# The low half of the hidden activations, moved from VectorE to GpSimd for 17 expert passes

## Chip, cores and metric

One Trainium2 chip, one core. The metric is device time in microseconds (us) of one launch. Before the change: median 723.32 us of 3 runs (722.53 to 726.41).

## What is computed

The input `x` is 16 sequences of 128 tokens, 256 wide (2048 rows). Four blocks are added to it in turn, each behind a layer norm:

1. attention 0 with 16 heads over a context,
2. eight experts, all of them applied to every token and weighted by a router (`h = silu(x Wg) * (x Wu)`, then `h Wd`, hidden width 256),
3. attention 1 with one head and a mask,
4. a top-1 switch layer with eight experts of hidden width 1024 and a capacity of 256 rows.

```python
gate = jnp.einsum('btd,edi->beti', x, Wg)
up = jnp.einsum('btd,edi->beti', x, Wu)
h = jax.nn.silu(gate) * up
e_out = jnp.einsum('beti,eid->betd', h, Wd)
out = jnp.einsum('bte,betd->btd', weights, e_out)
```

## The kernel before

Products of the first three blocks are kept accurate by splitting each operand into a high half, which is the value rounded to the matmul type, and a low half, which is the value less its high half. `product` (L1621) then issues three matmuls for each of two 128-row chunks: high by high, high by low, low by high.

**Expert passes.** Tokens are taken in four groups of 512 (`G`), and each group goes through eight experts, so there are 32 passes n = 0 to 31. A pass has two halves m = 0, 1 of 128 hidden units. For each half TensorE runs `gate_up` (L1762, twelve matmuls of 512 columns into the banks GA and UP), ScalarE runs `silu` (L625), VectorE multiplies (`h_mult`, L1106, recorded at L1110), ScalarE makes the high half (`h_high`, L632, recorded at L637), and VectorE subtracts to get the low half (`h_low`, L1112, recorded at L1115). TensorE's `down` (L1780) follows in two halves of twelve matmuls of 256 columns, and VectorE adds them into `x_all` (`accumulate`, L1117, recorded at L1126). TensorE's `product` has its matmuls at L1626, whatever they multiply.

**Steps.** The order of the work is written out by hand, once for each engine, as a loop over steps b. From b = 4 on, step b has the attention-0 work of one sequence and two passes, fa = 2(b - 4) - 1 and fb = 2(b - 4). So step 8 has the passes 7 and 8, and step 16, the last, has 23 and 24. Passes 25 to 31 are written out after the loop, among the work of attention 1. In the steps 8, 12 and 16 a group of tokens ends: the router's logits and `distance` (L1166) are made there, TensorE takes `x1_transpose` (L1754) ahead of `gate_up(fb, 0)`, and it waits for VectorE's `norm1` (L1084, whose one-column steps are at L1090 to L1095). In the steps 9 and 13 VectorE also computes the routing weights: `zones` (L1176) between `h_mult(fa, 0)` and `h_low(fa, 0)`, `two_best` (L1185) after `h_mult(fa, 1)`, `expert_weights` (L1190) after `norm1`; its small steps are at L1143 to L1147 and L1178 to L1200. `down(fa - 1, ...)` waits for them through `accumulate`. In odd steps up to 11, `k_low` (L1028, recorded at L1031) comes behind `h_low(fb, 0)`, and TensorE's `xn_transpose` waits for it.

**GpSimd's queue.** In a step b it has `diagonals(2b + 1)` (L2212, a 128x1024 product), in odd steps up to 11 `ctx0_low` (L2199), `x_with_bias(b)` (L2252), `diagonals(2b + 2)` and, in odd steps up to 11, `k_masks` (L2203). Until step 7 it also splits the expert weights (`split_parts`, L2220). After the loop, in this order, come the split of the second attention's weights, the low half of its context, and a bias:

```python
            pool.tensor_copy(wa[0][:, 0:3, :, :], wa1_raw).then_inc(s_wa1_hi, 1)
            pool.wait_ge(s_wa1_hi, 1)
            pool.tensor_tensor(wa[1][:, 0:3, :, :], wa1_raw, wa[0][:, 0:3, :, :], ALU.subtract).then_inc(s_wa1_lo, 1)
...
            ctx_low(0)
            value_bias(0)
```

These are L2303, L2305, L2314 and L2327. TensorE's first work behind step 16 is `gate_up(25, 0)` and then `k1_project(0)` (L1942), which waits for both low halves (`s_wa1_lo` and `c3_lo`) before it issues twelve matmuls of 512 columns.

**Semaphores.** `hh` counts the high halves, `hl` the low halves. `silu(n, m)` waits for the low half of two halves earlier, since it reuses that `gu` buffer; `down(n, 0)` waits for both low halves of its pass.

Of the kernel before, what the change touches and what calls it, by code (L numbers as in the profile page):

```python
# [8 lines left out]
ALU = mybir.AluOpType  # L9
# [11 lines left out]
T = B * S  # L21
GB = 4
# [3 lines left out]
E = 8  # L26
I0 = 256
NF = G * E
# [7 lines left out]
ROW = D + 4  # L36
# [64 lines left out]
def block_kernel(nc, x, ctxT, maskf, mask0, gx, gf, wa0, bcols, bv0, bo0, w0, wrs, temp, wa1, bv1,  # L101
                 w1, w2, const, out, slots, kept):
    with ExitStack() as ctx:
        def sem(name):
            return ctx.enter_context(nc.semaphore(name))
# [27 lines left out]
        fill = sb("fill", ROW)  # L133
# [142 lines left out]
        s_c = [sem(f"ctx_loaded{i}") for i in range(2)]  # L276
        s_setup = Steps(sem("vector_setup_step"), 0)
        s_wa_hi, s_wa_lo = sem("attn_weights_high"), sem("attn_weights_low")
        s_bo = sem("bias_gated")
        s_tanh, s_fill, s_wr = sem("tanh_ready"), sem("fill_ready"), sem("router_weights_split")  # L280
        s_wc = sem("second_router_weights_step")

# [24 lines left out]
        lg, lgc, lgt = sem("logits_ready"), sem("logits_copied"), sem("logits_transposed")  # L308
        r_z, r_inh, r_dist, r_in, r_out = (sem(n) for n in ("routing_z", "sigmoid_exp", "distance", "zone_exp", "free_exp"))
        s_wexp = sem("routing_weights_ready")  # L310
        re_step = Steps(sem("routing_step"), 0)
        sg = {}

        def signal(name, per):
# [77 lines left out]

        def runs(n):
            return 0 <= n < NF

        def mix_banks(g):

# [554 lines left out]
        def _(dve):  # L952
# [32 lines left out]

            def fill_ready():
                su.done(dve.memset(fill[:, 0:ROW - 1], 0.0))
                dve.memset(fill[:, ROW - 1:ROW], float(2 * T)).then_inc(s_fill, 1)

            def small_ready():  # L990
                su.done(dve.memset(ones_before[:, :], 0.0))
# [119 lines left out]

            def h_low(n, m):  # L1112
                i = 2 * n + m
                dve.wait_ge(hh, i + 1)
                dve.tensor_tensor(hT[n % 2][1][:, m, :], gu[i % 2], hT[n % 2][0][:, m, :], ALU.subtract).then_inc(hl, 1)  # L1115

# [20 lines left out]
                return col.rearrange("p (t o) -> p t o", o=1).to_broadcast([P, GB, E])  # L1137

            def seq(ins):
                dve.wait_ge(re_step.sem, re_step.done(ins))  # L1140

            def first_of_max(src, dst):
                seq(dve.tensor_reduce(rs[2], src, AX.X, ALU.max))  # L1143
# [1051 lines left out]
        def _(pool):  # L2195
# [7 lines left out]
            def k_masks(h):  # L2203
                for m in range(2):
                    pool.wait_ge(k_hi, 2 * h + m + 1)
                    if h >= 2:
                        pool.wait_ge(sc_q, 4 * (h - 1))
                    pool.tensor_tensor(kM[h % 2][:, m, :, :], kT[h % 2][0][:, m:m + 1, :].to_broadcast([P, 2, HT]),
                                       parity[:, :].rearrange("p (r o) -> p r o", o=1).to_broadcast([P, 2, HT]), ALU.mult
                                       ).then_inc(k_m, 1)  # L2210

            def diagonals(u):  # L2212
                pool.wait_ge(mx_ok, u + 1)
                if u:
                    pool.wait_ge(sc_k, u)
                pool.tensor_tensor(diag, neg_ident[:, :].rearrange("p (o q) -> p o q", o=1).to_broadcast([P, 8, P]),  # L2216
                                   mx[u % 2].rearrange("p (h o) -> p h o", o=1).to_broadcast([P, 8, P]), ALU.mult
                                   ).then_inc(dg, 1)
# [11 lines left out]
            def gate_up_split(n):  # L2230
                i = n % 2
                pool.wait_ge(s_raw2[i], 16 * (n // 2) + 16)
                if n >= 2:
                    pool.wait_ge(up, 2 * (n - 2) + 2)
                    pool.wait_ge(s_kept[i], 16 * (n // 2))
                split_parts(n, 0, GU, gu_hi, gu_lo)
# [6 lines left out]
            def router_ready():  # L2243
# [5 lines left out]
                pool.wait_ge(s_wr, 3)  # L2249
                pool.tensor_tensor(wr[1][:, 0, :, 0:E], wr_raw[:, 0, :, :], wr[0][:, 0, :, 0:E], ALU.subtract).then_inc(s_wr, 1)  # L2250

            def x_with_bias(b):  # L2252
                pool.wait_ge(ln0, b + 1)
                pool.tensor_tensor(x_all[:, b, 0:D], x_all[:, b, 0:D], bo0r, ALU.add).then_inc(xb_ok, 1)
# [9 lines left out]
            for b in range(STEPS):  # L2264
                fa, fb = experts_of(b)
                nxt = (b + 1) // 2 + 1
                if b < B:
                    diagonals(2 * b + 1)
                if 0 <= fa < E:
                    down_split(fa)  # L2270
                if b % 2 and nxt < NH:
                    ctx0_low(nxt)
                if 0 < fb < E:
                    gate_up_split(fb)
                if 0 < b < B:
                    x_with_bias(b)
                if b + 1 < B:
                    diagonals(2 * b + 2)
                if b == 0:
                    pool.wait_ge(s_bo, 1)  # L2280
                    x_with_bias(b)
                if b == 1:
                    router_ready()
                if b == 2:
                    pool.wait_ge(s_fill, 1)
                    pool.dma_start(slots[0:T, :].rearrange("(t p) c -> p t c", p=P),
                                   fill[:, :].rearrange("p (o c) -> p o c", o=1).to_broadcast([P, T // P, ROW])
                                   ).then_inc(s_disp, 16)
                if 0 < fb < E:
                    down_split(fb)  # L2290
                if b % 2 and nxt < NH:
                    k_masks(nxt)
                if b == GB - 1:
                    gate_up_split(0)
                    down_split(0)
                elif 0 < fb + 1 < E:
                    gate_up_split(fb + 1)
# [119 lines left out]
```

## Time and profile before

| | |
|---|---|
| median of the runs | 723.32 us (3 runs, 722.53 to 726.41) |
| the profiled execution | 720.0 us, of which the span is 718.2 us |
| mean granted TensorE clock | 0.975 |
| the steps 9 to 16 in the span | 234 to 450 us |
| passes 25 to 31 | up to 545 us |
| the switch layer | from about 615 us |

The span runs from the first to the last instruction. Times in the rows are from its start. A busy share says how long an engine executed, not that it was the bound; "idle before" names what an engine waited for. A row of several instructions in a timeline covers them from the first start to the last end.

### The profile page before, as it was taken

The numbers are of one execution on the slowest core, as the hardware profiler recorded it, in microseconds if no ns is written. First come the engines' busy times: TensorE is split into PE (matmuls) and PEld (weight loads), VectorE is DVE, ScalarE is ACT, GpSimd is POOL, SyncE is SP. The second block draws the span as 40 slices with busy tenths as digits, with TensorE's granted clock in tenths as the row PEclk, the third lists the DMA queues.
The fourth block names the chain that finished last, engine by engine and source line by source line (L and its number), as shares of the span: only waits on it lengthen the run. The fifth ranks groups of instructions, "written<-read, shape, count | busy, mean of one in ns | idle before, by whom it ended". The sixth has DMA issues, their size and how long they took to land.

```text
span 718.2 us, 12937 instructions
## 1 busy us (share of the span) xinstructions
PE 644.7 (90%) x4658; PEld 538.8 (75%) x4658; DVE 490.3 (68%) x1276; ACT 347.5 (48%) x568; POOL 253.3 (35%) x270
## 2 busy tenths in 40 slices
PE   4768699799899999989989988999997998999996
PEld 4556467688677788877768876798876773999995
DVE  6997887666868757666767764737756884655552
ACT  4424245265446555644635533446363532574751
POOL 3455736668751221231112402011013333363642
PEclk9999689899999999999999999999999999999998
DMA  7403213333644134322532532444322182864700
GB/s 199 171 16 129 95 45 140 135 137 133 235 157 163 63 118 143 123 89 89 180 118 100 177 117 88 162 147 165 114 89 73 45 275 84 305 209 147 247 16 29
DMA packets 43481, 94.55 MB, mean 132 GB/s; under 512 B 3535, under 2 KB 24399, under 8 KB 42400
## 3 DMA queue, kind: packets, MB, share of 16 engines
q1 hardware_dynamic: 41360, 87.64, 35.6%
q0 software_dynamic: 2064, 6.16, 2.4%
q8 instruction: 34, 0.56, 0.3%
q14 instruction: 23, 0.19, 0.1%
HBM read 72.96 MB, written 21.04 MB: 131 GB/s over the span
## 4 chain that ended last, share of the span: by engine, by line
PE 65%; DVE 22%; issue 7%; ACT 2%; DMA 1%; POOL 1%; ACTq 0%; DVEq 0%; SPq 0%; POOLq 0%
PE psum L1626 44%; PE psum L2175 6%; PE psum L1734 2%; PE psum L1704 2%; PE psum L1664 2%; PE psum L1698 2%; DVE work L998 1%; PE psum L1671 1%; DVE x_all L1126 1%; PE psum L1683 1%; DVE work L1110 1%; POOL slots L2320 1%; DVE work L1094 1%; PE psum L1741 1%; DVE work L1095 1%
## 5 line engine op out<-in xcount | busy, mean ns | idle before, releaser
L1626 PE MATMUL psum<-arena 128*128 128x256 f32 (+1 forms) x2544 | 436.7, 329 | 24.5 <-DVE x_all L1126 9.5
L1626 PEld LDWEIGHTS psum<-arena 128*128 128x128 f32 x2544 | 375.4, 194 | 68.5 <-DVE x_all L1126 8.1
L2216 POOL TENSOR_TENSOR diag<-neg_ident,work 128x1024 fp32r<-128x1024 f32 x32 | 60.9, 1904 | 225.1 <-DVE work L1057 225.1
L1110 DVE TENSOR_TENSOR work<-work,psum 128x512 f32<-128x512 f32 x64 | 43.9, 685 | 64.0 <-PE psum L1626 58.3
L637 ACT ACTIVATE arena<-work 128x512 fp32r<-128x512 f32 x64 | 40.3, 630 | 77.1 <-DVE work L1110 69.0
L1126 DVE SCALAR_TENSOR_TENSOR x_all<-psum,w_exp,x_all 128x256 f32<-128x256 f32 x128 | 55.8, 478 | 27.3 <-PE psum L1626 26.5
L630 ACT ACTIVATE work<-psum 128x512 f32<-128x512 f32 x64 | 38.2, 597 | 49.2 <-PE psum L1626 48.9
L1115 DVE TENSOR_TENSOR arena<-work,arena 128x512 fp32r<-128x512 f32 x64 | 48.6, 760 | 10.1 <-ACT arena L637 9.7
L605 ACT ACTIVATE work<-psum 128x1024 f32<-128x1024 f32 x32 | 32.8, 1026 | 35.8 <-PE psum L1704 31.3
L2175 PE MATMUL psum<-arena 128*128 128x256 f32 x384 | 47.9, 284 | 0.0
L1057 DVE TENSOR_REDUCE work<-psum 128x8 f32<-128x1024 f32 x32 | 39.0, 1220 | 12.9 <-PE psum L1683 12.8
L2175 PEld LDWEIGHTS psum<-arena 128*128 128x128 f32 x384 | 46.5, 192 | 0.0
L922 ACT ACTIVATE arena<-psum 128x256 fp32r<-128x256 f32 x64 | 22.2, 388 | 36.4 <-PE psum L1626 36.4
L1579 DVE SCALAR_TENSOR_TENSOR arena<-psum,arena 128x256 fp32r<-128x256 f32 x64 | 25.2, 421 | 20.9 <-ACT arena L922 20.6
L2227 POOL TENSOR_TENSOR arena<-work,arena 128x256 fp32r<-128x256 f32 (+1 forms) x64 | 39.0, 640 | 0.0
L2310 POOL TENSOR_TENSOR arena<-work,arena 128x2048 fp32r<-128x2048 f32 x7 | 32.5, 4650 | 12.4 <-ACT arena L769 12.3
L2327 POOL TENSOR_TENSOR x_all<-x_all,biasr 128x256 f32<-128x256 f32 x16 | 11.2, 730 | 71.9 <-ACT work L655 71.9
L1698 PE MATMUL psum<-arena 32*128 32x256 f32 x384 | 32.0, 299 | 2.6 <-DVE arena L1050 2.6
L630 ACT ACT_TABLE_LOAD x26 | 33.4, 1283 | 0.5
L2352 POOL DMA_INDIRECT out<-work,out_idx x16 | 15.9, 992 | 48.1 <-DVE work L1595 45.9
L2314 POOL TENSOR_TENSOR arena<-work,arena 128x1024 fp32r<-128x1024 f32 x4 | 10.0, 2496 | 60.4 <-ACT arena L663 60.2
L769 ACT ACTIVATE arena<-work 128x2048 fp32r<-128x2048 f32 x16 | 30.3, 1902 | 0.0
(203 smaller groups left out, 868.8 us busy)
## 6 DMA issues: line engine op xcount, KB each, us to landing
arena<-kept SPq DMA_DIRECT2D x24, 1024.0 KB, 5.6
work<-in_w SPq DMA_DIRECT2D x16, 1024.0 KB, 7.7
kept<-arena SPq DMA_DIRECT2D x8, 1536.0 KB, 6.0
arena<-kept SPq DMA_DIRECT2D x24, 512.0 KB, 4.9
work<-in_w SPq DMA_DIRECT2D x8, 768.0 KB, 8.0
slots<-fill POOLq DMA_DIRECT2D x1, 2080.0 KB, 8.9
work<-in_ctxT SPq DMA_DIRECT2D x8, 256.0 KB, 3.2
work<-in_ctxT SPq DMA_DIRECT2D x4, 512.0 KB, 5.3
```

Source lines behind the costliest of these rows:

```text
L605: act.activation(probs[u % 2], ps[:, ST:ST + 2, :].rearrange("p j (h q) -> p (j h) q", q=P), ACT.Exp, scale=DH ** -0.5).then_inc(ex, 1)
L630: act.activation(gu[i % 2], ps[:, GA, :], ACT.Silu).then_inc(sl, 1)
L637: act.activation(hT[n % 2][0][:, m, :], gu[i % 2], ACT.Copy).then_inc(hh, 1)
L1057: dve.tensor_reduce(mx[u % 2], ps[:, MX:MX + 2, :].rearrange("p j (h k) -> p (j h) k", k=P), AX.X, ALU.max).then_inc(mx_ok, 1)
L1110: dve.tensor_tensor(gu[i % 2], gu[i % 2], ps[:, UP, :], ALU.mult).then_inc(hm, 1)
L1115: dve.tensor_tensor(hT[n % 2][1][:, m, :], gu[i % 2], hT[n % 2][0][:, m, :], ALU.subtract).then_inc(hl, 1)
L1126: ins = dve.scalar_tensor_tensor(x_all[:, g * GB + t, 0:D], ps[:, DN, j * D:(j + 1) * D], w_exp[g % 2][:, t, e:e + 1], x_all[:, g * GB + t ...
L1626: mm = pe.matmul(dst, left(i, k), right(j, k), start=(n == 0), stop=(n == 3 * K2 - 1))
L1698: pe.matmul(ps[:, ST + j, m * 256:(m + 1) * 256], kT[h % 2][i][r:r + 32, m, t:t + P], qM[h % 2][jj][r:r + 32, m, :, t:t + P], start=False, ...
L2175: mm = pe.matmul(ps[:, bank, j * D:(j + 1) * D], h4[i][a][:, f, j * P:(j + 1) * P], w4[i][b][:, 1, f * D:(f + 1) * D], start=(f == 0 and n ...
L2216: pool.tensor_tensor(diag, neg_ident[:, :].rearrange("p (o q) -> p o q", o=1).to_broadcast([P, 8, P]), mx[u % 2].rearrange("p (h o) -> p h ...
L2227: pool.tensor_tensor(w2s[i][1][:, c:c + step], raw[i][:, c:c + step], w2s[i][0][:, c:c + step], ALU.subtract).then_inc(low, 1)
```

## The change

For n = 8 to 24 (`E <= n < NF - 7`, with E = 8 and NF = 32) GpSimd issues `h_low` and VectorE does not: 34 subtractions of 128x512. They stand in GpSimd's queue as `h_low(fa, 0)` before `x_with_bias(b)`, `h_low(fa, 1)` before `diagonals(2b + 2)`, `h_low(fb, 0)` behind it, and `h_low(fb, 1)` at the step's end, behind `k_masks`. Since `hl` is now raised by two engines, GpSimd waits once for VectorE's last count and VectorE once for GpSimd's. Two semaphores are merged into others (`re_step` into `vs`, `s_fill` into `s_bo`).

```diff
+        def split_by_gpsimd(n):
+
+            return E <= n < NF - 7
...
             def h_low(n, m):
                 i = 2 * n + m
+                if split_by_gpsimd(n):
+                    return
+                if m == 0 and n and split_by_gpsimd(n - 1):
+                    dve.wait_ge(hl, i)
                 dve.wait_ge(hh, i + 1)
                 dve.tensor_tensor(hT[n % 2][1][:, m, :], gu[i % 2], hT[n % 2][0][:, m, :], ALU.subtract).then_inc(hl, 1)
...
             def seq(ins):
-                dve.wait_ge(re_step.sem, re_step.done(ins))
+                dve.wait_ge(vs.sem, vs.done(ins))
...
+            def h_low(n, m):
+                i = 2 * n + m
+                if not split_by_gpsimd(n):
+                    return
+                if n == E and m == 0:
+                    pool.wait_ge(hl, 2 * E)
+                pool.wait_ge(hh, i + 1)
+                pool.tensor_tensor(hT[n % 2][1][:, m, :], gu[i % 2], hT[n % 2][0][:, m, :], ALU.subtract).then_inc(hl, 1)
...
+                if b > GB:
+                    h_low(fa, 0)
                 if 0 < b < B:
                     x_with_bias(b)
+                if b > GB:
+                    h_low(fa, 1)
                 if b + 1 < B:
                     diagonals(2 * b + 2)
+                if b > GB:
+                    h_low(fb, 0)
...
                 if b % 2 and nxt < NH:
                     k_masks(nxt)
+                if b > GB:
+                    h_low(fb, 1)
```

## Rows read from the trace of the kernel before

**Rows 1.** The page: busy time of each engine, and the chain by engine.
```profile
PE 644.7 (90%) x4658; PEld 538.8 (75%) x4658; DVE 490.3 (68%) x1276; ACT 347.5 (48%) x568; POOL 253.3 (35%) x270
...
PE 65%; DVE 22%; issue 7%; ACT 2%; DMA 1%; POOL 1%; ACTq 0%; DVEq 0%; SPq 0%; POOLq 0%
```

**Rows 2.** Steps 12, 13, 16: length, busy PE, PEld, DVE, ACT, POOL; clock; DMA.
```profile
318.20:349.00 30.80, 29.68 (x224) 24.34 (x222) 19.39 (x48) 16.81 (x28) 4.51 (x4) 1.00 0.32 107
349.00:376.50 27.50, 24.76 (x187) 20.06 (x186) 19.11 (x55) 13.37 (x18) 4.46 (x3) 1.00 0.38 126
...
423.30:450.00 26.70, 22.40 (x146) 18.80 (x145) 13.26 (x33) 9.19 (x17) 5.14 (x5) 0.94 0.34 118
```

**Rows 3.** TensorE's waits, 200 to 450 us: total, times, longest, in us.
```profile
PE psum L1626 <- DVE x_all L1126: 5.5, 6, 1.5
PE psum L1759 <- DVE work L998: 4.5, 3, 3.1
...
PE psum L1648 <- DVE arena L1031: 1.8, 1, 1.8
```

**Rows 4.** Single lines over the whole span: shortest/median/longest in ns, first and last start.
```profile
L1115 DVE TENSOR_TENSOR arena<-work,arena x64: 680/691/2614, 102.4 to 538.5; 128x512 fp32r<-128x512 f32 x64
L2201 POOL TENSOR_TENSOR arena<-work,arena x8: 1257/1286/1294, 4.3 to 291.3; 128x512 fp32r<-128x512 f32 x8
L2303 POOL CAST arena<-work x1: 1471/1471/1471, 403.5 to 403.5; 128x1536 fp32r<-128x1536 f32 x1
L2305 POOL TENSOR_TENSOR arena<-work,arena x1: 3496/3496/3496, 405.0 to 405.0; 128x1536 fp32r<-128x1536 f32 x1
L2314 POOL TENSOR_TENSOR arena<-work,arena x4: 2377/2384/2838, 440.1 to 561.8; 128x1024 fp32r<-128x1024 f32 x4
```

**Rows 5.** Timelines of GpSimd and VectorE (start, length), and the line L1094.
```profile
406.44 2.61 DVE L1115 TENSOR_TENSOR arena<-work,arena 128x512 fp32r<-128x512 f32 x1
...
119.19 3.27 POOL L2227 TENSOR_TENSOR arena<-work,arena 128x256 fp32r<-128x256 f32 x4
...
119.19 0.78 DVE L1147 TENSOR_TENSOR work<-work 128x32 f32<-128x32 f32 x1
...
L1094 DVE TENSOR_SCALAR work<-work x48: 272/273/277, 49.0 to 437.2; 128x1 f32<-128x1 f32 x48
```

**Rows 6.** Timelines of four engines in step 9 (start, length, idle before).
```profile
237.87 0.63 ACT L637 ACTIVATE arena<-work 128x512 fp32r<-128x512 f32 x1 [0.19 <-DVE work L1110]
...
238.95 0.19 DVE L1144 TENSOR_TENSOR work<-work 128x32 f32<-128x32 f32 x1
...
240.68 0.68 DVE L1110 TENSOR_TENSOR work<-work,psum 128x512 f32<-128x512 f32 x1
...
237.12 0.74 POOL L2254 TENSOR_TENSOR x_all<-x_all,biasr 128x256 f32<-128x256 f32 x1
...
249.06 7.34 PE L1626 MATMUL psum<-arena 128*128 128x256 f32 x48 [1.48 <-DVE x_all L1126]
```

**Rows 7.** Timelines of VectorE and ScalarE in step 11.
```profile
310.09 1.34 DVE L1115 TENSOR_TENSOR arena<-work,arena 128x512 fp32r<-128x512 f32 x1
311.36 0.86 DVE L1031 SCALAR_TENSOR_TENSOR arena<-psum,biasc,arena 128x256 fp32r<-128x256 f32 x2
...
309.31 0.82 ACT L583 ACTIVATE arena<-psum,biasc 128x256 fp32r<-128x256 f32 x2
```

**Rows 8.** Timelines of VectorE and TensorE in step 16.
```profile
434.45 0.69 DVE L1115 TENSOR_TENSOR arena<-work,arena 128x512 fp32r<-128x512 f32 x1 [0.26 <-ACT arena L637]
435.06 0.42 DVE L1087 BATCH_NORM_STATS2 work<-x_all 128x6 f32<-128x256 f32 x1
...
439.12 10.07 PE L1626 MATMUL psum<-arena 128*128 128x256 f32 x42 [0.44 <-DVE x_all L1126]
```

**Rows 9.** Timelines of ScalarE and TensorE from the end of step 16.
```profile
450.02 0.63 ACT L637 ACTIVATE arena<-work 128x512 fp32r<-128x512 f32 x1 [1.55 <-DVE work L1110]
...
449.46 9.89 PE L1626 MATMUL psum<-arena 128*128 128x256 f32 x48
```

More of the change, by code:

```diff
@@ L278, in block_kernel @@
         s_wa_hi, s_wa_lo = sem("attn_weights_high"), sem("attn_weights_low")
-        s_bo = sem("bias_gated")
-        s_tanh, s_fill, s_wr = sem("tanh_ready"), sem("fill_ready"), sem("router_weights_split")
+        s_bo = sem("bias_gated_and_fill")
+        s_tanh, s_wr = sem("tanh_ready"), sem("router_weights_split")
         s_wc = sem("second_router_weights_step")
@@ L310, in block_kernel @@
         s_wexp = sem("routing_weights_ready")
-        re_step = Steps(sem("routing_step"), 0)
         sg = {}
@@ L987, in fill_ready @@
                 su.done(dve.memset(fill[:, 0:ROW - 1], 0.0))
-                dve.memset(fill[:, ROW - 1:ROW], float(2 * T)).then_inc(s_fill, 1)
+                dve.memset(fill[:, ROW - 1:ROW], float(2 * T)).then_inc(s_bo, 1)
             def small_ready():
@@ L2284, in _ @@
                 if b == 2:
-                    pool.wait_ge(s_fill, 1)
+                    pool.wait_ge(s_bo, 3)
                     pool.dma_start(slots[0:T, :].rearrange("(t p) c -> p t c", p=P),
```

## Prediction

> **What bounds the kernel now.** I read the page first. TensorE is busy for 90% of the span and the chain that ended last lies on it for 65% and on VectorE for 22% [rows 1]. So VectorE's 68% is no bound by itself, and what the change can give back is only the time that TensorE waits for VectorE in the steps 9 to 16, where the moved instructions stand. Three views size that. The waits of TensorE between 200 and 450 us show 5.5 us behind `accumulate`, 4.5 us behind the layer norm ahead of `x1_transpose`, 1.8 us behind `k_low` [rows 3]. The busy time by stage says where: TensorE is idle for 1.12 us in step 12 (30.80 less 29.68), 2.74 us in step 13 and 4.30 us in step 16 [rows 2]; step 9 has a wait of 1.48 us [rows 6]. The reader is to see that the stock is under 12 us in all, spread over few places, and that steps without such a wait can give nothing.
>
> GpSimd has much room (4.5 to 5.1 us busy in steps of 27 to 31 us [rows 2]), but it executes in order, and its first work after step 16 is needed by TensorE at once. That place decides, below.
>
> **What an instruction costs on either side.** The removed one takes 691 ns on VectorE by its median. On GpSimd the same shape and types take 1286 ns by the row of `ctx0_low`, with a spread of 37 ns [rows 4]. 34 of them are 23.5 us less on VectorE and 43.7 us more on GpSimd. Each of the low halves is ready some 0.6 us later than now, or earlier where VectorE was held up. That delay costs nothing: `down(fa, 0)` stands behind the scores and `gate_up(fb, 0)`, and `silu` needs the low half of two halves before. The diagonals behind `h_low(fa, 1)` are covered too: the maximum that they wait for stands behind `norm1` in VectorE's order, well after the high half that `h_low(fa, 1)` waits for. No DMA is issued by GpSimd after step 2, so no transfer is moved. The merged semaphores change no wait in substance, since the order on each engine stays: nothing.
>
> **The two engines exclude each other.** `h_low` at 406.44 took 2.61 us and ended at 409.05, 0.54 us after GpSimd's 3.50 us subtraction that had started at 405.0 ended [rows 4, 5]. A 128x32 product of VectorE took 0.78 us beside GpSimd's weight split, against 0.19 for the same shape with GpSimd idle [rows 5, 6]. I read: a VectorE instruction with two operands in SBUF waits until the GpSimd instruction that runs beside it is over. The 48 one-column steps of `norm1` don't wait: 272 to 277 ns, though some of them ran while GpSimd was splitting weights (steps 4 to 7) [rows 5].
>
> The Trainium skill, "SBUF — State Buffer", section "Who interferes with whom", has the two sharing one read and one write port under an exclusive lock, taken by VectorE's instructions with two SBUF inputs and also by `tensor_scalar` in its two-port modes. The waits above agree with the first half; by the second `norm1` would wait for `h_low(fa, 1)` too, and the gains of the steps 12 and 16 would go (+1.7 us); the row of 48 speaks against it, and I go by the row.
>
> **Steps 9 and 13, the routing weights.** Here VectorE's chain of small steps is what TensorE waits for. It loses two `h_low`, 0.60 us from start to next start each: -1.2 us if nothing collides. But GpSimd's `h_low` starts when the high half is ready, and that is in the middle of the chain. In step 9 the high half ends at 238.50 [rows 6], so GpSimd runs from about 238.6 to 239.9. The 128x32 step due at 238.95 then waits until 239.9, and the next until `x_with_bias` (0.74 us [rows 6]), now queued behind, is over at 240.7. Three more steps at about 0.22 us put `h_mult(9, 1)` at about 241.45 instead of 240.68: +0.8. The second `h_low` begins some 0.75 us behind the end of that product (ScalarE's 0.63 and the hand-over) and again covers the last steps of `two_best`: one of them is held for about 1.3 us, while the 0.6 us subtraction is gone: +0.7. So +1.5 us in each step, between -1.2 (no collision) and +2.0 (each collision at its full 1.29 us). I take +1.5, since rows 5 show just this with the same lines: +3.0 for both.
>
> **Step 11.** `h_low` took 1.34 us at 310.09, ahead of `k_low` at 311.36, whose input from ScalarE was done at 310.13 [rows 7]. Without it `k_low` starts at about 310.2: -1.2 us, of a wait of 1.8 [rows 3]. **Steps 12 and 16.** VectorE was free at 434.19 (434.45 less 0.26), and `norm1` began at 435.06 [rows 8]: -0.85 us in step 16. Step 12 has the same order and 1.12 us of idle time [rows 2]: -0.85. Step 8 keeps its pass 7 on VectorE, and 10, 14 and 15 have no TensorE wait behind a moved instruction: nothing. Together -2.9 us.
>
> **The end of step 16.** GpSimd now splits the second attention's weights at 403.5 to 408.5 [rows 4], long before they are needed, since it has nothing left to do in step 16. After the change that work stands behind `h_low(24, 1)`, whose high half ends at 450.65 [rows 9]. From there GpSimd needs 0.1 (hand-over) + 1.29 + 1.47 + 3.50 + 2.38 us [rows 4] with 0.1 between: 459.5. TensorE's 48 matmuls from 449.46 take 9.89 us and are `down(23, 1)` (6 units of 512 columns), `gate_up(25, 0)` (12), `k1_project(0)` (12), `gate_up(25, 1)` (12): 0.235 us a unit, so `k1_project(0)` is due at 449.46 + 18 x 0.235 = 453.7 [rows 9]. It now waits until 459.5: +5.8 us. What covered the split was step 16; nothing covers it now. Everything behind it on TensorE follows: the passes 25 to 31 keep it almost fully busy, so nothing gives the time back. VectorE's `distance` and `zones` collide with GpSimd in the same 9 us, but TensorE stands then. Bounds: 5.0 if TensorE arrives late, 7 if VectorE's small steps take turns in between.
>
> **The clock.** In step 16 the granted clock means 0.94 where the steps 12 and 13 have 1.00 [rows 2]: part of it ran at the lower of the two levels, 1.2 GHz instead of 2.4, right after the 3.1 us wait [rows 3]. The 42 matmuls from 439.12 are 36 units and took 10.07 us, against 8.5 at 0.235 [rows 8]: 1.5 us. A wait of 5.8 us should bring the same: +1.5. Step 16's own wait falls to 2.3 us, which may spare its 1.5; the waits of steps 9 and 13 grow to about 3 us, which may cost 1.5 each. I take these three together as nothing, with -1.5 and +3.0 as ends.
>
> **Sum.** +3.0 - 2.9 + 5.8 + 1.5 = +7.4 us. The profiled execution took 720.0 us (span 718.2 and 1.8 around it): 727.4. The median of the runs shown is 3.3 us above it, so 730.7.
>
> **Rivals.** (1) VectorE's queue just gets shorter, with no collision in the steps 9 and 13: -2.4 instead of +3.0, so +2.0 and 725.3, or 723.8 with step 16's clock spared. That isn't slower beyond what can be told. It decides if GpSimd's turn falls between VectorE's two-input steps; for it speaks that `tensor_reduce` steps lie between them, against it the 0.78 us [rows 5]. (2) The clock falls after the longer waits of steps 9 and 13 as well: +10.4, 733.7. (3) The weight split keeps its cover and VectorE gains in full: -2.4 - 2.9 and step 16's 1.5 of clock, 716.5. It needs GpSimd to be through 3 us after the high half at 450.65; its four instructions are 8.6 us, so only a mistake of mine about the order gives it. (4) The change moves busy time alone, and no wait of TensorE changes: 723.3; against it stands the end of step 16.
>
> **How the numbers follow.** The forecast has 0.60, rival 1 0.20, rival 2 0.14, rivals 3 and 4 0.03 each. A measurement of this kernel can tell about 0.5%, 3.6 us, from no change. The forecast, rival 2 and 0.04 of rival 1 (where the end of step 16 takes 7 us) are slower by more: 0.78. The rest of rival 1 and rival 4 are within: 0.19. Rival 3 is faster: 0.03. The range goes from 724.5, in the middle of rival 1, to 736.0, rival 2 with the upper bounds of the end of step 16 and of one collision (+1.2, +0.5, and rounding); it leaves out some 0.19.
>
> **What would show it.** Right: TensorE waiting some 6 us for GpSimd's L2314 line at `k1_project(0)`, the weight split starting right behind the last `h_low`; small VectorE steps of 0.9 to 1.3 us in `zones` and `two_best` of steps 9 and 13; `k_low` and `norm1` earlier in 11, 12 and 16; a stretch of low clock after the long wait. Wrong: TensorE's wait at `k1_project(0)` under 3 us, or the waits of steps 9 and 13 gone.

## The result: 731.7 us where 723.9 us were measured beside it

The changed kernel took 731.73 us in the median of 4 runs (731.41 to 734.04), the kernel before 723.88 us (722.53 to 726.41) in runs beside it. The ratio is 1.0143, with a 95% interval of 1.0105 to 1.0181: slower, by more than can be taken for noise. The profiled execution of the changed kernel took 731.47 us, of which the span is 729.7 us, at a mean granted clock of 0.965; before it was 720.0, 718.2 and 0.975.

Lines of the code have moved: `product` is now L1633 (was L1626), `h_mult` L1113, `h_high` L640, VectorE's `h_low` L1122, GpSimd's new `h_low` L2266, `accumulate` L1133, the layer norm's last step L1001, `k_low` L1034, the split of the second attention's weights L2327 and L2329, the low half of its context L2338.

The page first, against [rows 1]: busy time of each engine with its share and its instructions, then the chain by engine.

```profile
PE 652.5 (89%) x4658; PEld 545.4 (75%) x4658; DVE 476.3 (65%) x1242; ACT 347.6 (48%) x568; POOL 296.6 (41%) x304
...
PE 63%; DVE 22%; issue 7%; POOL 2%; ACT 2%; DMA 1%; ACTq 0%; DVEq 0%; SPq 0%; POOLq 0%
```

VectorE lost 34 instructions but only 14.0 us of busy time (490.3 to 476.3), where 34 x 0.691 us is 23.5: some of what it gave away came back as steps that were held up. TensorE does the same 4658 matmuls and is busy for 7.8 us longer (644.7 to 652.5): the same work at a lower clock. GpSimd is up by 43.3 us, as 34 x 1.288 says (43.8), and now has 2% of the chain.

The two lines of `h_low` over the span (shortest, median, longest in ns; first and last start):

```profile
L2266 POOL TENSOR_TENSOR arena<-work,arena x34: 1268/1291/1302, 222.6 to 454.2; 128x512 fp32r<-128x512 f32 x34
L1122 DVE TENSOR_TENSOR arena<-work,arena x30: 679/692/1345, 101.3 to 549.9; 128x512 fp32r<-128x512 f32 x30
```

TensorE's waits between 198 and 470 us, the answer to [rows 3] (total, times, longest, in us). The stretch is 22 us longer than that of [rows 3], so that it takes in `k1_project(0)`, which now starts at 462.77 us.

```profile
PE psum L1633 <- DVE x_all L1133: 5.5, 6, 1.6
PE psum L1633 <- POOL arena L2338: 5.4, 1, 5.4
PE psum L1766 <- DVE work L1001: 4.9, 4, 2.3
PE psum L1633 <- DVE work L1113: 2.3, 1, 2.3
...
PE psum L1655 <- DVE arena L1034: 0.4, 1, 0.4
```

Nothing was saved at `accumulate` (5.5 us as before). The wait for `k_low` fell from 1.8 to 0.4. At the top stands a new wait, for GpSimd. This is where it comes from, first GpSimd's timeline from the end of step 16 (start, length, idle before and what ended it):

```profile
454.16 1.30 POOL L2266 TENSOR_TENSOR arena<-work,arena 128x512 fp32r<-128x512 f32 x1 [1.75 <-ACT arena L640]
455.39 1.48 POOL L2327 CAST arena<-work 128x1536 fp32r<-128x1536 f32 x1
456.95 3.42 POOL L2329 TENSOR_TENSOR arena<-work,arena 128x1536 fp32r<-128x1536 f32 x1
460.33 2.34 POOL L2338 TENSOR_TENSOR arena<-work,arena 128x1024 fp32r<-128x1024 f32 x1
```

Then TensorE's timeline in the same place:

```profile
452.89 4.44 PE L1633 MATMUL psum<-arena 128*128 128x256 f32 x24
462.77 8.05 PE L1633 MATMUL psum<-arena 128*128 128x512 f32 x24 [5.44 <-POOL arena L2338]
```

And ScalarE's high half, then VectorE's steps:

```profile
453.45 0.63 ACT L640 ACTIVATE arena<-work 128x512 fp32r<-128x512 f32 x1 [1.55 <-DVE work L1113]
...
455.73 1.18 DVE L1178 TENSOR_SCALAR work<-work 128x32 f32<-128x32 f32 x1 [1.71 <-ACT work L644]
...
457.32 3.08 DVE L1180 TENSOR_SCALAR work<-work 128x32 f32<-128x32 f32 x1
```

The high half was done at 454.08 (453.45 and 0.63 on ScalarE). GpSimd's four instructions follow one another without a gap, and TensorE's `k1_project(0)` starts at 462.77, right behind the last. It had been free since 457.33 (452.89 and 4.44). These two 128x32 steps of VectorE, which took 0.18 us in the kernel before, are held until the GpSimd instruction beside each is over.

Now step 9, against [rows 6]: VectorE's timeline,

```profile
237.59 0.97 DVE L1151 TENSOR_TENSOR work<-work 128x32 f32<-128x32 f32 x1
238.59 0.66 DVE L1152 TENSOR_TENSOR work<-work,cst 128x32 f32<-128x32 f32 x1
...
239.96 0.69 DVE L1113 TENSOR_TENSOR work<-work,psum 128x512 f32<-128x512 f32 x1
...
241.45 1.27 DVE L1154 TENSOR_TENSOR work<-work 128x32 f32<-128x32 f32 x1
```

and GpSimd's:

```profile
237.22 1.29 POOL L2266 TENSOR_TENSOR arena<-work,arena 128x512 fp32r<-128x512 f32 x1 [1.41 <-ACT arena L640]
238.46 0.74 POOL L2270 TENSOR_TENSOR x_all<-x_all,biasr 128x256 f32<-128x256 f32 x1
241.39 1.29 POOL L2266 TENSOR_TENSOR arena<-work,arena 128x512 fp32r<-128x512 f32 x1 [2.18 <-ACT arena L640]
```

Three steps that take 0.19 us with GpSimd idle took 0.97, 0.66 and 1.27. The first ended as GpSimd's `h_low` did. The second was held by `x_with_bias` behind it. The third started 0.06 us after the second `h_low` and ended with it. Step 13 shows the same three steps at 0.97, 0.66 and 1.28.

TensorE's rows behind the waits of steps 9, 13, 15 and 16:

```profile
246.93 0.44 PE L1766 MATMUL psum<-cst,work 128*128 128x128 f32 x2 [0.94 <-DVE work L1001]
248.96 8.82 PE L1633 MATMUL psum<-arena 128*128 128x256 f32 x48 [1.59 <-DVE x_all L1133]
...
361.95 0.44 PE L1766 MATMUL psum<-cst,work 128*128 128x128 f32 x2 [0.94 <-DVE work L1001]
363.97 1.89 PE L1633 MATMUL psum<-arena 128*128 128x256 f32 x12 [1.59 <-DVE x_all L1133]
366.93 8.22 PE L1633 MATMUL psum<-arena 128*128 128x256 f32 x36 [1.06 <-DVE x_all L1133]
...
423.03 4.62 PE L1633 MATMUL psum<-arena 128*128 128x512 f32 x18 [2.35 <-DVE work L1113]
...
441.65 0.44 PE L1766 MATMUL psum<-cst,work 128*128 128x128 f32 x2 [2.32 <-DVE work L1001]
442.52 10.10 PE L1633 MATMUL psum<-arena 128*128 128x256 f32 x42 [0.44 <-DVE x_all L1133]
```

Read the lengths, not the waits alone. The same places of steps 13 and 15 in the kernel before:

```profile
366.96 5.84 PE L1626 MATMUL psum<-arena 128*128 128x256 f32 x36 [1.25 <-DVE x_all L1126]
...
420.33 3.09 PE L1626 MATMUL psum<-arena 128*128 128x512 f32 x18 [2.00 <-DVE work L1110]
```

The 48 matmuls of step 9 took 7.34 us before [rows 6] and take 8.82. The 36 of step 13 took 5.84 and take 8.22; the 18 of step 15 took 3.09 and take 4.62. The number of matmuls and their shapes are the same, so this is the clock, and the windows over exactly these stretches say so (length; busy PE, PEld, DVE, ACT, POOL; granted clock; DMA share; GB/s). They are the stretches behind the waits of steps 9, 13, 15, 16 and of `k1_project(0)`:

```profile
248.90:257.80 8.90, 8.84 (x50) 8.31 (x51) 4.59 (x10) 2.07 (x4) 5.23 (x4) 0.81 0.21 61
366.90:375.20 8.30, 8.27 (x40) 7.34 (x44) 1.58 (x4) 1.23 (x2) 1.36 (x2) 0.68 0.24 71
423.00:427.60 4.60, 4.57 (x22) 3.90 (x22) 1.45 (x3) 1.75 (x3) 1.62 (x2) 0.63 0.12 18
442.50:452.60 10.10, 10.08 (x43) 8.21 (x43) 1.90 (x4) 5.22 (x10) 1.29 (x1) 0.83 0.07 28
462.70:470.80 8.10, 8.03 (x26) 6.39 (x27) 3.78 (x14) 4.73 (x8) 2.74 (x4) 0.69 0.00 0
```

The kernel before in the stretches of steps 13 and 16 and of `k1_project(0)` (those of 9 and 15 had 1.00 as well):

```profile
366.90:372.80 5.90, 5.84 (x40) 5.24 (x44) 2.16 (x4) 1.19 (x2) 0.18 (x1) 1.00 0.35 96
...
439.10:449.20 10.10, 10.07 (x43) 8.28 (x44) 2.59 (x5) 5.22 (x10) 5.14 (x5) 0.83 0.02 6
453.70:459.30 5.60, 5.60 (x26) 4.57 (x26) 3.38 (x13) 4.16 (x6) 0.00 (x0) 1.00 0.48 150
```

A mean below 1.00 says that part of the stretch ran at the lower of the two levels, 1.2 GHz. Before, this was so in one of the five stretches; now it is so in all five.

Put together, from the start of each step's first matmul of `gate_up(fa, 0)` in either trace, the 11.5 us between the two spans fall so (us; "clock" is the added length of the matmuls named above, "rest" what remains; the rows are rounded one by one):

| stretch | forecast | measured | of it clock | rest |
|---|---|---|---|---|
| up to step 9 | 0 | -1.4 | | -1.4 |
| step 9 | +1.5 | +2.7 | +1.5 | +1.2 |
| step 11 | -1.2 | -1.8 | | -1.8 |
| step 12 | -0.85 | -0.9 | | -0.9 |
| step 13 | +1.5 | +3.6 | +2.4 | +1.3 |
| step 15 | 0 | +1.9 | +1.5 | +0.3 |
| step 16 | -0.85 | -0.8 | 0 | -0.8 |
| its end, to the transposes of attention 1 | +5.8 and +1.5 | +8.0 | +2.4 | +5.6 |
| all | +7.4 | +11.4 | +7.8 | +3.6 |

Steps 10 and 14 differ by nothing, and behind the last row the distance stays the same to the end. The 1.4 us up to step 9 are no work of the change: the distance stands at 1.4 to 1.5 us from 140 us on, and the first moved instruction starts at 222.6. The stretches of low clock fall at other places ahead of that (mean granted clock 0.95 against 0.94).

### The profile page after: what moved, and what is told of

Same layout as the page of the kernel before. It is cut to its first block, busy times and chain, and to the rows that moved or that the text cites. A ratio compares the mean times of both kernels' runs of the same rounds, so it can differ in the third digit from the quotient of the medians.

```text
span 729.7 us, 12936 instructions
## 1 busy us (share of the span) xinstructions
PE 652.5 (89%) x4658; PEld 545.4 (75%) x4658; DVE 476.3 (65%) x1242; ACT 347.6 (48%) x568; POOL 296.6 (41%) x304
## 4 chain that ended last, share of the span: by engine, by line
PE 63%; DVE 22%; issue 7%; POOL 2%; ACT 2%; DMA 1%; ACTq 0%; DVEq 0%; SPq 0%; POOLq 0%
PE psum L1633 43%; PE psum L2182 6%; PE psum L1711 2%; PE psum L1741 2%; PE psum L1705 2%; PE psum L1671 2%; DVE work L1001 1%; DVE x_all L1133 1%; PE psum L1678 1%; PE psum L1690 1%; DVE work L1097 1%; POOL slots L2344 1%; DVE work L1113 1%; PE psum L1748 1%; DVE work L1098 1%
## 5 line engine op out<-in xcount | busy, mean ns | idle before, releaser
L1633 PE MATMUL psum<-arena 128*128 128x256 f32 (+1 forms) x2544 | 446.0, 334 | 29.6 <-DVE x_all L1133 9.5
L1633 PEld LDWEIGHTS psum<-arena 128*128 128x128 f32 x2544 | 383.2, 198 | 75.1 <-issue 13.3
L1113 DVE TENSOR_TENSOR work<-work,psum 128x512 f32<-128x512 f32 x64 | 43.9, 686 | 79.0 <-PE psum L1633 71.3
L2266 POOL TENSOR_TENSOR arena<-work,arena 128x512 fp32r<-128x512 f32 x34 | 43.8, 1288 | 105.0 <-ACT arena L640 105.0
L640 ACT ACTIVATE arena<-work 128x512 fp32r<-128x512 f32 x64 | 40.3, 630 | 79.5 <-DVE work L1113 67.7
L1133 DVE SCALAR_TENSOR_TENSOR x_all<-psum,w_exp,x_all 128x256 f32<-128x256 f32 x128 | 55.8, 477 | 32.2 <-PE psum L1633 31.3
L2182 PEld LDWEIGHTS psum<-arena 128*128 128x128 f32 x384 | 46.5, 192 | 0.0
L2334 POOL TENSOR_TENSOR arena<-work,arena 128x2048 fp32r<-128x2048 f32 x7 | 32.5, 4646 | 12.4 <-ACT arena L772 12.3
L1705 PEld LDWEIGHTS psum<-arena 32*128 32x128 f32 x384 | 25.3, 188 | 3.1 <-issue 3.1
```

The source lines that it names most:

```text
L640: act.activation(hT[n % 2][0][:, m, :], gu[i % 2], ACT.Copy).then_inc(hh, 1)
L1113: dve.tensor_tensor(gu[i % 2], gu[i % 2], ps[:, UP, :], ALU.mult).then_inc(hm, 1)
L1133: ins = dve.scalar_tensor_tensor(x_all[:, g * GB + t, 0:D], ps[:, DN, j * D:(j + 1) * D], w_exp[g % 2][:, t, e:e + 1], x_all[:, g * GB + t ...
L1633: mm = pe.matmul(dst, left(i, k), right(j, k), start=(n == 0), stop=(n == 3 * K2 - 1))
L1705: pe.matmul(ps[:, ST + j, m * 256:(m + 1) * 256], kT[h % 2][i][r:r + 32, m, t:t + P], qM[h % 2][jj][r:r + 32, m, :, t:t + P], start=False, ...
L2182: mm = pe.matmul(ps[:, bank, j * D:(j + 1) * D], h4[i][a][:, f, j * P:(j + 1) * P], w4[i][b][:, 1, f * D:(f + 1) * D], start=(f == 0 and n ...
```

## Experiments

The theory: three things cost, and they are separate. (a) The weight split, pushed behind step 16 in GpSimd's order. (b) The collisions in `zones` and `two_best` of steps 9 and 13. (c) The clock, which falls after TensorE's waits. The rivals: that only one of (a) and (b) matters, or that the change is slower by something else, such as the merged semaphores. Every ratio below is to the kernel before, run on the same chip beside it, with its 95% interval.

### e0: the changed program, with the subtraction left on VectorE

```diff
         def split_by_gpsimd(n):
 
-            return E <= n < NF - 7
+            return False
```

> The changed kernel with split_by_gpsimd always false: the two merged semaphores and nothing else. I expect the time of the kernel before, a ratio of 1.000 within 0.003. Rival (the merged counters add a wait to VectorE's small steps): a ratio over 1.003.

Measured: 723.18 us (12 runs), ratio 1.0018 (0.9993 to 1.0043). The merged semaphores and the new order of names cost nothing that can be told. What the change costs is the 34 subtractions.

### e5: the changed kernel again

No edit. It was run beside e0, e6 and e7.

> The changed kernel itself, for a ratio beside the others of this call: 1.014, as the first runs gave. If the true loss were that of the forecast alone, 7.4 of 724, the ratio would be 1.010; both lie in the first interval.

Measured: 731.01 us (6 runs, 725.22 to 735.57), ratio 1.0124 (1.0076 to 1.0171), with the same wait of 5.43 us at `k1_project(0)`. The slowdown repeats. The clock repeats in four of the five stretches (8.82 us in step 9, 4.62 in step 15, 10.08 in step 16, 8.00 at `k1_project(0)`), but step 13's 36 matmuls took 5.84 us, behind the same first two waits and a third of 1.24:

```profile
371.52 5.84 PE L1633 MATMUL psum<-arena 128*128 128x256 f32 x36 [1.24 <-DVE x_all L1133]
```

### e1: the weight split early in GpSimd's order

Part (a) alone is undone: the split stands at the start of step 16, ahead of `h_low(23, 0)`.

```diff
+            def second_attention_weights():
+                pool.wait_ge(s_wa1, 16)
...
+                pool.tensor_tensor(wa[1][:, 0:3, :, :], wa1_raw, wa[0][:, 0:3, :, :], ALU.subtract).then_inc(s_wa1_lo, 1)
...
             for b in range(STEPS):
...
+                if b == B:
+                    second_attention_weights()
                 if b < B:
                     diagonals(2 * b + 1)
...
-            pool.wait_ge(s_wa1, 16)
...
-            pool.tensor_tensor(wa[1][:, 0:3, :, :], wa1_raw, wa[0][:, 0:3, :, :], ALU.subtract).then_inc(s_wa1_lo, 1)
```

> The changed kernel, with GpSimd's split of the second attention's weights put ahead of its work of step 16 instead of behind the last low half. If the loss at the end of step 16 is the queue order, TensorE's wait of 5.44 us at k1_project(0) falls to about 0.8 us (only the low half of the context, 2.34 us, is still behind the last low half, and TensorE comes 3 us after the high half), the 24 matmuls behind it take 5.6 us instead of 8.05, and the time falls by 4.6 + 2.4 = 7 us, from 731.7 to about 724.7. Rival (the loss is in the collisions of steps 9 and 13 and in the clock there): the time falls by under 2 us. Either way the waits of steps 9 and 13 stay (0.94, 1.59 and 1.06 us).

Measured: 726.13 us (11 runs), ratio 1.0068 (1.0039 to 1.0097). TensorE's timeline at `k1_project(0)`:

```profile
458.27 2.98 PE L1633 MATMUL psum<-arena 128*128 128x512 f32 x12 [0.56 <-issue]
461.94 3.02 PE L1633 MATMUL psum<-arena 128*128 128x512 f32 x12 [0.69 <-ACT work L633]
```

The 5.44 us are down to 0.56, the time of the context's low half, which still stands behind the last `h_low` and ends at 458.16 (455.77 and 2.39); `gate_up(25, 1)` then waits 0.69 us for `silu`. The 24 matmuls run at the upper level (2.98 and 3.02 for twelve each). The ratio fell by 0.0075 against that of the first comparison and by 0.0056 against e5: 4 to 5.4 us, where the end of step 16 had cost 8.0 in the profile; the two small waits that are left (0.56 and 0.69) are part of the difference, and the clock, which the section below takes up, can be the rest. So (a) is shown; in the profile it is the largest part (by the ratios it can't be told from (b), below). The waits and held steps of 9 and 13 were unchanged here (the 36 matmuls of step 13 took 8.09 us, though the 48 of step 9 took 7.36, at the upper level), and the kernel stayed slower than before.

### e2: the two subtractions of steps 9 and 13 held back

Part (b) alone: in passes 9 and 17 GpSimd waits until VectorE is past `two_best` and the residual has been added.

```diff
                 if n == E and m == 0:
                     pool.wait_ge(hl, 2 * E)
+                if n in (E + 1, 2 * E + 1):
+                    pool.wait_ge(x1, GB + n // 2 + 1)
                 pool.wait_ge(hh, i + 1)
```

> The changed kernel, in which GpSimd starts the low halves of passes 9 and 17 only when VectorE has added the residual, so behind the small steps of zones and two_best; same instructions on the same engines. If VectorE's two-input steps are held by GpSimd, all of them go back to 0.19 us, norm1 starts some 1.9 us earlier in steps 9 and 13 (0.97 + 0.66 + 1.27 less 3 x 0.19, of which TensorE's own pace takes some back), TensorE's waits there fall by over 1.5 us each, and with shorter waits the low clock behind them (1.5 and 2.4 us) may go: 731.7 falls to between 725 and 729. Rival (no collision; the steps were late for another reason): the steps of 0.97, 0.66 and 1.27 us stay and the time stays within 1 us. The wait at k1_project(0) stays 5.4 us in both.

Measured: 726.58 us (6 runs), ratio 1.0079 (1.0048 to 1.0111). VectorE's timeline in step 9:

```profile
237.30 0.19 DVE L1151 TENSOR_TENSOR work<-work 128x32 f32<-128x32 f32 x1
...
241.18 0.43 DVE L1090 BATCH_NORM_STATS2 work<-x_all 128x6 f32<-128x256 f32 x1
...
243.91 0.71 DVE L1001 TENSOR_SCALAR work<-x_all,work 128x256 f32<-128x256 f32 x1
```

TensorE's:

```profile
246.70 7.35 PE L1633 MATMUL psum<-arena 128*128 128x256 f32 x48 [0.77 <-DVE x_all L1133]
```

The held steps are back at 0.19. `norm1` begins 5.69 us after the start of `h_mult(9, 0)` (241.18 less 235.49), where the changed kernel needs 7.95 (243.73 less 235.78): 2.26 us. TensorE's two waits of 0.94 and 1.59 are one of 0.77, and its matmuls ran at the upper level in steps 9 (7.35) and 13 (5.84). The wait at `k1_project(0)` stayed at 5.43, as it must. So (b) is shown too: some 4 us by the ratios, and separate from (a).

### e3: both undone, and the context's low half early too

The edits of e1 and e2, and:

```diff
+                if b == B:
+                    ctx_low(0)
                 if b > GB:
                     h_low(fb, 0)
...
-            ctx_low(0)
             value_bias(0)
```

> Both edits, and the low half of the context also ahead of the low halves of pass 24. If queue order and collisions are the whole loss, what is left is the gain of steps 11, 12 and 16 (1.7 + 0.9 + 0.8 us) and some 0.6 us in each of steps 9 and 13, so about 4 us under the kernel before: near 720. Rival (moving the subtractions costs something else, for instance that each low half is 0.6 us later): about the time before, 724, or more.

Measured: 719.66 us (12 runs, 712.63 to 723.48), ratio 0.9971 (0.9943 to 0.9999). All waits of TensorE between 440 and 470 us:

```profile
PE psum L1633 <- DVE x_all L1133: 1.2, 1, 1.2
```

With both places mended the same 34 subtractions on GpSimd make the kernel no slower, and by its interval just faster. e1 and e2 took 3.2 to 5.4 us each off the changed kernel by the ratios, e3 took 11.0 to 12.4: both costs go, and some more. What is over their sum goes with the third edit (the two waits of 0.56 and 0.69 us that e1 left are gone) or with the clock; these were not separated.

### e4: unread matmuls in the wait

Part (c): the wait at `k1_project(0)` is kept, and TensorE does twenty matmuls in it whose results nobody reads.

```diff
             gate_up(25, 0)
+            pe.wait_ge(r_z, G)
+            keep_warm(20)
             k1_project(0)
```

> The changed kernel, with 20 matmuls whose result nobody reads put on TensorE between gate_up(25, 0) and k1_project(0), where it stands still. They take some 4.5 us inside the wait of 5.4 us. If the low clock behind the wait comes from TensorE's standing still, the 24 matmuls behind it take 5.6 us instead of 8.05 and the time falls by 2.4 us, to about 729.3. Rival (the clock there is low for another reason, or the wait alone is the loss): the time stays within 0.5 us of 731.7.

Measured: 728.94 us (6 runs), ratio 1.0113 (1.0080 to 1.0147). TensorE's timeline:

```profile
460.88 5.69 PE L1633 MATMUL psum<-arena 128*128 128x512 f32 x24 [1.11 <-issue]
```

The 24 matmuls take 5.69 us, at a granted clock of 1.00 between 460.8 and 466.6, where they took 8.05, 8.00 and 7.82 in the three profiles with an empty wait (changed kernel, e5, e2). So what I put down to the clock is the clock, and it hangs on the idle time ahead: 2.4 us in this profile. In the time it could not be told: e4 and the changed kernel have overlapping intervals.

### e6: e3 with unread matmuls in the waits of steps 15 and 16

Eight of them, twice, ahead of the UP half of `gate_up(22, 1)` and ahead of `x1_transpose` in step 16.

```diff
+                if (n, m) == (22, 1):
+                    pe.wait_ge(mx_ok, UNITS)
+                    keep_warm(8)
...
+                if b == B:
+                    keep_warm(8)
```

> The version with both edits and the early low half of the context, and besides eight matmuls whose result nobody reads in each of TensorE's two waits of 2.3 us, in steps 15 and 16. If standing still brings the low clock, the 18 matmuls behind the first take 3.1 us instead of 4.4 and the 42 behind the second 8.5 instead of 11.1: 3.9 us less than without, a ratio of 0.992. Rival: the clock falls all the same, ratio 0.997 as without.

Measured: 718.48 us (12 runs, 712.15 to 722.40), ratio 0.9951 (0.9921 to 0.9982). TensorE's timeline:

```profile
410.52 1.90 PE L1827 MATMUL psum<-hide,ident_b 128*128 128x512 bf16 x8
413.03 3.09 PE L1633 MATMUL psum<-arena 128*128 128x512 f32 x18 [0.61 <-DVE work L1113]
...
431.00 8.50 PE L1633 MATMUL psum<-arena 128*128 128x256 f32 x42 [0.44 <-DVE x_all L1133]
```

In e3's profile the same two groups took 4.41 and 11.10 us. The profile does all that was expected; the median moved by 1.2 us where more had been expected, and its interval overlaps e3's. The profiled execution was the shortest of the twelve; that the clock fell elsewhere in the others would explain it, and no trace of them shows it.

### e7: e3 with pass 7 on GpSimd as well

```diff
-            return E <= n < NF - 7
+            return E - 1 <= n < NF - 7
...
-                if n == E and m == 0:
-                    pool.wait_ge(hl, 2 * E)
+                if n == E - 1 and m == 0:
+                    pool.wait_ge(hl, 2 * E - 2)
```

> The version with both edits and the early low half of the context, with pass 7 moved to GpSimd as well. In step 8 TensorE waits 0.68 us for norm1 and 0.44 for accumulate, and h_low(7, 1) lies ahead of both on VectorE, just as in step 12, where moving it gave 0.87: so 0.8 us less than without, ratio 0.996 against 0.997. Rival: GpSimd is still splitting weights at the start of step 8, so h_low(7, 0) and with it silu come late, and the gain is nothing or a loss.

Measured: 715.42 us (7 runs, 712.75 to 717.71), ratio 0.9923 (0.9891 to 0.9955). Step 8 has the order of steps 12 and 16, and its wait of 0.68 us ahead of `x1_transpose` is gone, as step 12's was. That is less than the difference to e3: in this profile steps 15 and 16 had no low clock (3.09 and 8.50 us). Step 16's wait is e3's, 2.32. Step 15's is 2.00 where e3 has 2.34, and it is so in e8 too, so that part came with the program. How much of its lead is pass 7, how much the shorter wait and how much the clock is open.

### e8: e7 with the unread matmuls of e6

> Both edits, the early low half of the context, pass 7 on GpSimd and the matmuls in TensorE's waits of steps 15 and 16, all together. If their gains add, the ratio is about 0.990: the 0.9923 of the version with pass 7, less the low clock that steps 15 and 16 bring in some executions. Rival (the two gains were the same clock seen twice): 0.992 to 0.995.

Measured: 711.24 us (6 runs, 710.17 to 716.96) against 720.63 for the kernel before, ratio 0.9888 (0.9851 to 0.9925). This version beats both kernels. TensorE's waits between 198 and 470 us:

```profile
PE psum L1633 <- DVE x_all L1133: 5.3, 7, 1.2
...
PE psum L1766 <- DVE work L1001: 0.6, 1, 0.6
```

The wait for GpSimd is gone, and those ahead of `x1_transpose` are down from 4.9 us to 0.6. What is left is `accumulate`. The ratio is that of the first expectation, where the gains add, but its interval overlaps e7's. The unread matmuls alone were not tried in the kernel before, so the 1.1% is not the move's alone.

### e9: e3 with passes 9 and 17 on VectorE

Instead of being held back on GpSimd, the subtractions of the two passes go back to VectorE; the waits by which `hl` is handed from one engine to the other follow.

```diff
-            return E <= n < NF - 7
+            return E <= n < NF - 7 and n not in (E + 1, 2 * E + 1)
```

> The early splits, with the passes 9 and 17 back on VectorE, so that nothing of GpSimd runs beside zones and two_best, and the two subtractions stand in VectorE's queue again. If the collisions were the whole harm of these two passes, steps 9 and 13 are as in the kernel before (TensorE's waits of 1.48, 1.49 and 1.25 us), so the time is about 1.2 us over the version that starts them later: ratio 0.999. Rival (GpSimd doing them later costs elsewhere): equal to that version or below it, 0.997 or less.

Measured: 718.50 us (12 runs), ratio 0.9965 (0.9940 to 0.9990). TensorE's waits in steps 9 and 13 are 1.48, 1.49 and 1.24, those of the kernel before, against 0.77, 0.77 and 1.23 in e3. So in the profiles moving these two passes out of the way saves 0.7 us a step over leaving them on VectorE. In the time it doesn't show: 0.999 was expected, the ratio is the rival's, and e3 and e9 can't be told apart. In e9's profile step 15 had its shorter wait (1.99 us) and no low clock (3.08), which may hide it.

## Why the prediction was right

The forecast was 730.7 us in a range from 724.5 to 736.0, slower with a chance of 0.78; 731.73 was measured. The mechanisms were the right ones. One term was far too small, and others covered part of that.

**The price on either side.** 1286 ns on GpSimd was forecast, 1291 measured; 691 ns on VectorE is 692 in what is left. Right. Outside the places named one wait of TensorE between 200 us and `k1_project(0)` moved, that of step 15 (2.00 to 2.35). That GpSimd issues no DMA after step 2 is true of the steps alone: in the switch layer of the kernel before it issues 16, from 627 us on. Nothing hung on it, since the distance between the traces stays the same from `k1_project(0)` to the end.

**The two engines exclude each other.** Right for steps with two operands in SBUF, and the row of the 48 one-column steps held: 272 to 275 ns again, though GpSimd's `h_low` ran beside some of them. In step 16 `norm1`'s one-column steps ran while GpSimd's `h_low` did (438.71 to 439.98):

```profile
438.71 1.27 POOL L2266 TENSOR_TENSOR arena<-work,arena 128x512 fp32r<-128x512 f32 x1 [3.11 <-ACT arena L640]
...
439.50 0.28 DVE L1097 TENSOR_SCALAR work<-work 128x1 f32<-128x1 f32 x1
```

Its wider `tensor_scalar` began at 441.18, after it. The prediction read more into the second half of the rule than it states: the Trainium skill, "SBUF — State Buffer", section "Who interferes with whom", says that `tensor_scalar` can contend, when its operands meet the conditions of a two-port mode. The one-column steps were not held here, and wider ones were, as the last section shows.

**Steps 9 and 13, +1.5 each.** Without the clock +1.2 and +1.3 were measured. The place of the collisions was right, down to the second being held by `x_with_bias` and a step of `two_best` by the second `h_low`. `h_mult(9, 1)` was forecast 0.8 us late; it started at 239.96 where 239.32 would have been in time (240.68 less the 1.36 us by which the step began earlier), so 0.64.

**Rival 1's price.** Without collisions I gave a gain of 1.2 us a step. In e2 and e3 TensorE's waits fell by 0.7 us: 1.48 to 0.77 in step 9, and 1.49 to 0.77 in step 13, where the second stayed at 1.2. Shortening VectorE's chain there gives less than what is removed.

**Steps 11, 12 and 16, -2.9.** -1.8, -0.9 and -0.8: right within 0.6.

**The end of step 16, +5.8.** 5.44 was measured. The chain from the end of the high half to TensorE's start was forecast at 8.85 us and took 8.69 (454.08 to 462.77). This was the largest term of the sum, and e1 removed it.

**The clock, +1.5 in all.** This is the step that was mis-sized. I took 1.5 us behind the new wait and let the steps 9, 13 and 16 cancel, with -1.5 and +3.0 as ends. In the profile it was 2.4 at `k1_project(0)`, 1.5 in step 9, 2.4 in step 13, 1.5 in step 15, and step 16 kept its own 1.5 though its wait fell from 3.15 to 2.32: 7.8 us. Rival 2 had the mechanism, for steps 9 and 13. Step 15, where I had seen nothing, has it too, behind a wait that grew from 2.00 to 2.35, because VectorE's `h_mult(22, 0)`, which TensorE waits for there, starts later:

```profile
422.28 0.69 DVE L1113 TENSOR_TENSOR work<-work,psum 128x512 f32<-128x512 f32 x1 [0.29 <-issue]
```

VectorE stands for 0.29 us there and waits for nothing that the profile shows. It does so in all seven profiles where this wait is 2.34 or 2.35 (the changed kernel, e1 to e6) and in none of the five where it is 1.99 to 2.01 (before, e0, e7, e8, e9), counting in e6 and e8 the time that the unread matmuls fill. Why is open.

The twelve profiles side by side show what belongs to the program and what to the execution (us; "filled" is a wait with unread matmuls in it):

| matmuls | waits ahead | length in the profiles |
|---|---|---|
| step 9, 48 | 1.48 or less | 7.34 to 7.36 in all eight |
| | 0.94 and 1.59 (held steps) | 8.82, 8.82, 7.36, 7.35 (changed, e5, e1, e4) |
| step 13, 36 | 1.49 or less, then 1.23 to 1.25 | 5.84 in all eight |
| | 0.94, 1.59, then 1.06 to 1.24 (held steps) | 8.22, 5.84, 8.09, 7.77 (changed, e5, e1, e4) |
| step 15, 18 | 1.99 or 2.00 | 3.08 or 3.09 in all four |
| | 2.34 or 2.35 | 4.41 to 4.62 in all six |
| | filled | 3.09, 3.08 (e6, e8) |
| step 16, 42 | 2.32 or 3.15 | 10.04 to 10.10 in eight, 11.10 in e3, 8.50 in e7 |
| | filled | 8.50 in both (e6, e8) |
| `k1_project(0)`, 24 | none | 5.61 to 5.80 in all seven |
| | 5.43 or 5.44 | 8.05, 8.00, 7.82 (changed, e5, e2) |
| | filled | 5.69 (e4) |

In steps 9 and 13 the clock never fell without the held steps and fell in six of eight places with them: the collisions brought it. Which of the two steps it took differs between executions of the same work. So one profile's clock is in part a draw, and so is the 11.5 us between the two spans. The medians differ by 7.9 us (731.73 less 723.88) and, in e5, by 9.5.

**How near the number came.** That is partly luck. For the profiled execution the forecast was 727.4, and 731.47 was measured. Of the 4.1 us that are missing, the clock made 6.3 more and the rest of the table 2.3 less, of which 1.4 us up to step 9 have nothing to do with the change. The 3.3 us that I added for the median covered most of it: they belonged to a profile of before that was short, and the changed kernel's profiled execution stands at its median.

**What can't be told.** How often the clock falls behind a wait of given length was not measured. Of e3's runs (712.63 to 723.48) one has a trace; that their spread comes from the clock is a guess.

## What to carry to other kernels

When work is moved to an idle engine, ask first what stands behind it in that engine's order, and who needs that: an engine with 35% busy time still had one place where its next result was wanted at once, and in the profile that place cost more than the rest. Then look at which short steps of the other engine fall beside the moved ones, and set the moved ones off by a wait where those steps are the path. With both places mended the same move was no loss, and with pass 7 moved too and TensorE's waits filled with unread matmuls it was a gain of 1.1%.

A term for the clock that comes from one profile is in part a draw: give it a range, and judge such a change by the ratio of many runs.
